# A gated linear recurrence: numerator and denominator of its quotient summed on TensorE

**Trace summary.** The page is one execution under the profiler, slowest core; times in us unless marked ns, Lnnn a source line. Parts: engine busy times, 40 slices in busy tenths (PEclk is TensorE's granted clock), DMA queues, the critical chain, the costliest instruction groups (busy, mean ns, idle before and its releaser), DMA issues. The chain is left out here.

```text
span 1767.3 us, 29911 instructions
## 1 busy us (share of the span) xinstructions
PE 1440.9 (82%) x9238; PEld 1130.4 (64%) x9238; DVE 1106.0 (63%) x2779; ACT 990.0 (56%) x2393; POOL 778.3 (44%) x640
## 2 busy tenths in 40 slices
PE   6889999999999369999968999987822468999882
PEld 5778888888887235555546766665622457788771
DVE  4555666666655667777636343445679776777774
ACT  4766666666666247777663343423467484555442
POOL 3545656665665121111000166641255305777773
PEclk9999999999999679999977899997955558999996
DMA  4111000000000253223123288841000077999996
GB/s 131 49 60 37 1 1 1 1 1 1 1 1 1 71 131 84 69 69 84 30 85 105 80 217 232 219 111 48 1 0 1 0 259 220 240 240 239 231 242 164
DMA packets 91039, 166.06 MB, mean 94 GB/s; under 512 B 11840, under 2 KB 64720, under 8 KB 88592
## 3 DMA queue, kind: packets, MB, share of 16 engines
q1 hardware_dynamic: 67808, 132.35, 24.3%
q0 software_dynamic: 22656, 31.76, 9.6%
q10 hardware_dynamic: 432, 0.20, 0.0%
HBM read 125.51 MB, written 38.23 MB: 93 GB/s over the span
## 5 line engine op out<-in xcount | busy, mean ns | idle before, releaser
L302 POOL TENSOR_TENSOR all_ctx<-all_ctx,A_sin 128x512 f32<-128x512 f32 x128 | 165.5, 1293 | 233.4 <-ACT all_ctx L332 233.4
L841 DVE TENSOR_REDUCE B_negmax<-bank 128x2 f32<-128x512 f32 x256 | 164.6, 688 | 51.2 <-PE bank L763 49.0
L690 ACT ACTIVATE B_pr<-bank 128x512 f32<-128x512 f32 x256 | 147.9, 602 | 72.0 <-PE bank L754 69.9
L331 ACT COPY all_ctx<-bank 64x512 f32<-64x512 f32 x128 | 74.8, 585 | 180.2 <-DVE A_qT L495 177.2
L2336 PE MATMUL bank<-F_t,F_w 128*128 128x128 f32 x1264 | 155.8, 277 | 0.4 <-ACT F_t L2231 0.4
L2336 PEld LDWEIGHTS bank<-F_t,F_w 128*128 128x128 f32 x1264 | 149.2, 194 | 0.8 <-issue 0.8
L2174 POOL DMA_INDIRECT acc<-all_ctx,F_index x79 | 126.5, 1602 | 46.5 <-ACT all_ctx L2250 14.3
L763 PE MATMUL bank<-B_KS,B_QS 128*128 128x256 bf16 x512 | 102.2, 284 | 18.9 <-DMA B_QS<-spread 14.3
L185 PE MATMUL bank<-A_xT_hi,A_wqk_hi 128*128 128x512 f32 x256 | 108.4, 423 | 11.2 <-DVE A_wqk_lo L464 11.2
L754 PE MATMUL bank<-B_QS,B_KS 128*128 128x256 bf16 x512 | 99.6, 278 | 14.7 <-DMA B_QS<-B_shift 10.1
L2167 POOL DMA_INDIRECT all_ctx<-rows,F_index x79 | 78.0, 987 | 71.5 <-DVE F_index L2448 47.8
(11 more groups left out here) (416 smaller groups left out, 4219.0 us busy)
## 6 DMA issues: line engine op xcount, KB each, us to landing
F_w<-in_m_wb SPq DMA_DIRECT2D x79, 514.0 KB, 4.7
C_lines<-in_f_wb SPq DMA_DIRECT2D x18, 608.0 KB, 5.4
BC_up<-in_f_wb SPq DMA_DIRECT2D x14, 608.0 KB, 4.5
spread<-B_part SPq DMA_DIRECT2D x16, 384.0 KB, 2.8
c_acc<-C_zero SPq DMA_DIRECT2D x2, 2304.0 KB
BC_down<-in_f_wb SPq DMA_DIRECT2D x7, 608.0 KB, 5.4
all_ctx<-in_wqk SPq DMA_DIRECT2D x16, 256.0 KB, 3.2
F_w_all<-in_m_w SPq DMA_DIRECT2D x1, 4096.0 KB, 13.5
```

Of the source, the lines that this page charges most:

```text
L302: nc.gpsimd.tensor_tensor(to, to, sin[:, None, :].to_broadcast([P, BG, P]), ALU.mult).then_inc(turned[i], 1)
L690: nc.scalar.activation(pr[h % (2 * HB)][:], s_ps[h % 2][:], ACT.Exp).then_inc(p_ready, 1)
L841: nc.vector.tensor_reduce(negmax[:, :, g], m_ps[g % 2][:], AX.X, ALU.max, negate=True).then_inc(max_ready, 1)
```

**Starting point.**

| | value |
|---|---|
| time, median of 3 runs | 1764.78 us (1764.14 to 1769.53) |
| profiled execution, its own time | 1769.08 us |
| profiled execution, span | 1767.3 us |
| granted clock of TensorE, mean | 0.896 |
| busy: TensorE, VectorE, ScalarE, GpSimd | 82%, 63%, 56%, 44% |
| first and last ScalarE exponential of the recurrence start at | 1299.9 and 1379.1 us |
| last VectorE operation of the stage starts at | 1412.84 us |

**Reference program.**

```python
def _wkv(w, u, k, v):
    def step(carry, kv_t):
        p, q, o = carry
        kt, vt = kv_t
        no = jnp.maximum(o, u + kt)
        A = jnp.exp(o - no)
        E = jnp.exp(u + kt - no)
        y = (A * p + E * vt) / (A * q + E)
        no2 = jnp.maximum(w + o, kt)
        A2 = jnp.exp(w + o - no2)
        E2 = jnp.exp(kt - no2)
        return ((A2 * p + E2 * vt, A2 * q + E2, no2), y)
    ...
x = _layernorm(x + _L1_xattn_ref(16, 128, 256, L1_xattn_w, L1_xattn_u, x, ctx_2048), axis=-1)
```

**Modification.** The sums of the numerator (`old` + `enter`) and of the denominator (`part` + the exponential NEW) are formed on TensorE. For each it multiplies the two summands with the identity, one after the other into the same bank of PSUM, which adds them and turns them into the layout of the rows at once. The VectorE addition `num`, the GpSimd addition `den` and the turning of `y` go. ScalarE reads the logarithm's argument from PSUM, one round later and ahead of the copies of `k` and `v` instead of behind the exponentials. VectorE forms the quotient behind the two scans instead of ahead of them, and subtracts it in the same round. `den_ps` and `num_ps` have one bank each; `enter`, `old` and `part` have two buffers now, `y` has one. On TensorE `gate_logits` stands last in a round instead of first; on ScalarE its copies still stand first. The rounds end one earlier.

```diff
-        for r in range(-1, U + 4):
+        for r in range(-1, U + 3):
...
-        u = r - 4
+        u = r - 3
         return range(u // KC * 2, u // KC * 2 + 2) if exists(u) and u % KC == KC - 1 else ()
...  GpSimd
-                    nc.gpsimd.tensor_tensor(den1[:], ex[i][:, OLD, :, 1:], qs[:, :, 0:P], ALU.mult).then_inc(den1_ready, 1)
-                    pool.wait_ge(den1_ready, r)
-                    reached(pool, off_ready, r - 2)
-                    nc.gpsimd.tensor_tensor(den[i][:], den1[:], ex[i][:, NEW, :, 1:], ALU.add).then_inc(den_ready, 1)
+                    reached(pool, den_made, r - 2)
+                    nc.gpsimd.tensor_tensor(part_[i][:], ex[i][:, OLD, :, 1:], qs[:, :, 0:P], ALU.mult).then_inc(part_ready, 1)
...  ScalarE, behind the copies of xr and ahead of those of k and v
+                if exists(r - 2):
+                    act.wait_ge(den_made, r - 1)
+                    nc.scalar.activation(logd[:], den_ps, ACT.Ln).then_inc(log_ready, 1)
+                    act.wait_ge(log_ready, r - 1)
+                    reached(act, inv_ready, r - 3)
+                    nc.scalar.activation(guess[c][:], logd[:], ACT.Exp, scale=-1.0).then_inc(guess_ready, 1)
...  ScalarE, at the end of the round
-                if exists(r - 1):
-                    i = 1 - c
-                    act.wait_ge(den_ready, r)
-                    nc.scalar.activation(logd[:], den[i][:], ACT.Ln).then_inc(log_ready, 1)
-                    act.wait_ge(log_ready, r)
-                    reached(act, inv_ready, r - 2)
-                    nc.scalar.activation(guess[i][:], logd[:], ACT.Exp, scale=-1.0).then_inc(guess_ready, 1)
...  TensorE
             def work(r, c, g):
-                for n in pairs(r):
-                    gate_logits(n)
+                if exists(r - 2):
+                    pe.wait_ge(part_ready, r - 1)
+                    reached(pe, off_ready, r - 2)
+                    for n in range(BG):
+                        nc.tensor.matmul(den_ps[:, n], part_[c][:, n], ident[:], start=True, stop=False)
+                        m = nc.tensor.matmul(den_ps[:, n], ex[c][:, NEW, n, 1:], ident[:], start=False, stop=True)
+                    m.then_inc(den_made, 1)
+                    pe.wait_ge(old_ready, r - 1)
+                    pe.wait_ge(enter_ready, r - 1)
+                    reached(pe, y_ready, r - 2)
+                    for n in range(BG):
+                        nc.tensor.matmul(num_ps[:, n], enter[c][:, n], ident[:], start=True, stop=False)
+                        m = nc.tensor.matmul(num_ps[:, n], old[c][:, n], ident[:], start=False, stop=True)
+                    m.then_inc(num_made, 1)
...  the turning of k and v stays here
-                if exists(r - 3):
-                    i = 1 - c
-                    pe.wait_ge(y_ready, r - 2)
-                    reached(pe, added, r - 4)
-                    for n in range(BG):
-                        m = nc.tensor.transpose(y_ps[i][:, n], y[i][:, n], ident[:])
-                    m.then_inc(y_turned, 1)
+                for n in pairs(r):
+                    gate_logits(n)
...  VectorE: off, inv and y of unit r - 2 move from ahead of the scans to behind them
-                    nc.vector.tensor_tensor(old[:], ex[i][:, OLD, :, 1:], ps[:, :, 0:P], ALU.mult).then_inc(old_ready, 1)
-                    dve.wait_ge(old_ready, r)
-                    dve.wait_ge(enter_ready, r)
-                    nc.vector.tensor_tensor(num[i][:], old[:], enter[:], ALU.add).then_inc(num_ready, 1)
-                if exists(r - 3):
-                    at = part(X, (r - 3) // KC, i)
-                    dve.wait_ge(y_turned, r - 2)
-                    nc.vector.tensor_tensor(at, at, y_ps[i][:], ALU.subtract).then_inc(added, 1)
+                    reached(dve, num_made, r - 2)
+                    nc.vector.tensor_tensor(old[i][:], ex[i][:, OLD, :, 1:], ps[:, :, 0:P], ALU.mult).then_inc(old_ready, 1)
+                if exists(r - 2):
+                    dve.wait_ge(guess_ready, r - 1)
+                    nc.vector.tensor_tensor(off[:], den_ps, guess[c][:], ALU.mult).then_inc(off_ready, 1)
+                    dve.wait_ge(off_ready, r - 1)
+                    nc.vector.scalar_tensor_tensor(inv[:], off[:], 2.0, guess[c][:], ALU.subtract,
+                                                   ALU.mult).then_inc(inv_ready, 1)
+                    dve.wait_ge(inv_ready, r - 1)
+                    dve.wait_ge(num_made, r - 1)
+                    nc.vector.tensor_tensor(y[:], num_ps, inv[:], ALU.mult).then_inc(y_ready, 1)
+                    at = part(X, (r - 2) // KC, c)
+                    dve.wait_ge(y_ready, r - 1)
+                    nc.vector.tensor_tensor(at, at, y[:], ALU.subtract).then_inc(added, 1)
```

More of the change, by code:

```diff
@@ L1731, in wkv @@
     qs = room.sb("qs", [P, BG, T1])
[L1732 to L1736, removed]
+    enter = [room.sb(f"enter{j}", [P, BG, P]) for j in range(2)]
+    old = [room.sb(f"old{j}", [P, BG, P]) for j in range(2)]
+    part_ = [room.sb(f"part{j}", [P, BG, P]) for j in range(2)]
     logd = room.sb("logd", [P, BG, P])
@@ L1740, in wkv @@
     inv = room.sb("inv", [P, BG, P])
-    y = [room.sb(f"y{j}", [P, BG, P]) for j in range(2)]
+    y = room.sb("y", [P, BG, P])
     norm = RowNorm(nc, room, X, eps, rows=False)
@@ L1744, in wkv @@
     v_ps = [room.ps([P, BG, P]) for j in range(2)]
-    y_ps = [room.ps([P, BG, P]) for j in range(2)]
+    num_ps, den_ps = (room.ps([P, BG, P]) for j in range(2))
     xr_ps, l_ps = room.ps([P, 512]), room.ps([P, 512])
@@ L1751, in wkv @@
     ev_ready, p_ready, q_ready, enter_ready, old_ready = room.sems("ev_ready p_ready q_ready enter_ready old_ready")
-    num_ready, den1_ready, den_ready, log_ready, guess_ready, off_ready, inv_ready, y_ready = room.sems(
-        "num_ready den1_ready den_ready log_ready guess_ready off_ready inv_ready y_ready")
-    y_turned, added = room.sems("y_turned added")
+    part_ready, den_made, num_made, log_ready, guess_ready, off_ready, inv_ready, y_ready = room.sems(
+        "part_ready den_made num_made log_ready guess_ready off_ready inv_ready y_ready")
+    added = room.sem("added")
     share_ready, scaled_ready, mean_made, centred_ready, x_turned, xr_copied, l_made = room.sems(
@@ L1791, in work @@
                     nc.gpsimd.tensor_tensor(ev[:, :, 1:], ex[i][:, ENTER, :, 1:], v[i][:], ALU.mult).then_inc(ev_ready, 1)
-                    reached(pool, num_ready, r - 1)
-                    nc.gpsimd.tensor_tensor(enter[:], ex[i][:, NEW, :, 1:], v[i][:], ALU.mult).then_inc(enter_ready, 1)
+                    reached(pool, num_made, r - 2)
+                    nc.gpsimd.tensor_tensor(enter[i][:], ex[i][:, NEW, :, 1:], v[i][:], ALU.mult).then_inc(enter_ready, 1)
                     pool.wait_ge(q_ready, r)
-                    nc.gpsimd.tensor_tensor(den1[:], ex[i][:, OLD, :, 1:], qs[:, :, 0:P], ALU.mult).then_inc(den1_ready, 1)
-                    pool.wait_ge(den1_ready, r)
-                    reached(pool, off_ready, r - 2)
-                    nc.gpsimd.tensor_tensor(den[i][:], den1[:], ex[i][:, NEW, :, 1:], ALU.add).then_inc(den_ready, 1)
+                    reached(pool, den_made, r - 2)
+                    nc.gpsimd.tensor_tensor(part_[i][:], ex[i][:, OLD, :, 1:], qs[:, :, 0:P], ALU.mult).then_inc(part_ready, 1)
             nc.gpsimd.memset(share[:], 1.0 / D).then_inc(share_ready, 1)
@@ L1831, in work @@
                     act.wait_ge(arg_ready, r + 1)
-                    reached(act, num_ready, r - 1)
-                    reached(act, den_ready, r - 1)
+                    reached(act, old_ready, r - 1)
+                    reached(act, part_ready, r - 1)
+                    reached(act, den_made, r - 1)
                     nc.scalar.activation(ex[c][:, :, :, 1:].rearrange("p k b t -> p (k b) t"),
@@ L1911, in work @@
                 i = 1 - c
[L1912 to L1920, removed]
                 if exists(r - 1):
                     dve.wait_ge(ex_ready, r)
-                    reached(dve, den1_ready, r - 1)
+                    reached(dve, part_ready, r - 1)
                     nc.vector.tensor_tensor_scan(flat(qs), ex[i][:, CARRY].rearrange("p b t -> p (b t)"),
@@ L1930, in work @@
                     dve.wait_ge(p_ready, r)
-                    nc.vector.tensor_tensor(old[:], ex[i][:, OLD, :, 1:], ps[:, :, 0:P], ALU.mult).then_inc(old_ready, 1)
-                    dve.wait_ge(old_ready, r)
-                    dve.wait_ge(enter_ready, r)
-                    nc.vector.tensor_tensor(num[i][:], old[:], enter[:], ALU.add).then_inc(num_ready, 1)
-                if exists(r - 3):
-                    at = part(X, (r - 3) // KC, i)
-                    dve.wait_ge(y_turned, r - 2)
-                    nc.vector.tensor_tensor(at, at, y_ps[i][:], ALU.subtract).then_inc(added, 1)
-                    if i == KC - 1:
-                        h = (r - 3) // KC
-                        dve.wait_ge(added, r - 2)
```

(5 more changed lines are left out.)

**Forecast.** The prediction took VectorE as the bound: about 9 us gained in the loop and 5 at the end, 14 in all, less 10 lost to late guesses, so 4 us less. Forecast 1760.5 us, range 1752 to 1769.

**After the run.** Change in run time: -0.28%.

The changed kernel takes 1764.36 us against 1769.50 us for the kernel before (medians of 20 runs each in the same series). The ratio is 0.9972, with a 95% interval from 0.9960 to 0.9984, so 0.28% faster, about 5 us. The profiled execution took 1763.85 us, its span is 1762.1 us.

What follows compares the result with a forecast made beforehand.

Steps and rivals of the forecast that it cites:

- Step one: VectorE's loop: one addition of 1.55 us per unit goes, about 9 us saved over six full rounds.
- Step two: End of the stage: VectorE's 4.46 us wait for the turned quotient goes with the turning, counted as 5 us gained.
- the losses: Late guess behind the router's work, in two full rounds and the drain: 10 us lost in the likely mix.
- Step three: Router's work ahead of the logarithm: guess some 5 us late in two full rounds and once in the drain.
- the price at the lower clock: Late guesses give back about 10 us if TensorE's clock stays at 0.50, little if it gets 2.4 GHz.
- The products, counted at 2.2 us per sum: TensorE: 16 small products per unit, denominator and numerator 2.2 us each, for which TensorE has room.

Runs made afterwards that it cites:

- second series: The changed kernel timed once more against the kernel before, nothing altered: ratio 0.9986 (0.9970 to 1.0003), stage 126.7 us.

**Why the forecast of about 4 us less held, and which of its steps did not.**

The forecast was 1760.5 us from 1764.78 us (the median of three runs; twenty gave 1769.50), 0.24% less; measured was 0.28% less (0.16% to 0.40%), and 0.14% less (from 0.30% less to 0.03% more) in a second series. Its net came close, but in part by luck: three of its terms were off and partly cancelled, and in the stage that was changed the traces show a gain of 1.6 to 1.8 us only.

**The main cause.** The change takes VectorE's additions for the numerator away, 12.4 us in the stage, and gives nearly all of it back as waits for the guess of 1/den, which grow from 3.5 to 16.3 us. Three of the four waits (3.96, 2.62 and 5.39 us) come where ScalarE copies rows for the router ahead of the logarithm, and TensorE gets to these rows only behind both sums and the turning of k and v. With all router work moved into the last round, the stretch from the first to the last exponentials (the loop) falls from 78.4 to 69.9 us and no wait for the guess is left in it. From VectorE's first scan of q to its last the same move brings 7.0 us, and the two waits that go there are 6.6 of them. The fourth wait, 4.33 us for the last unit, is not the router's alone: 4.0 us stayed with the router's work moved, as the products of a denominator start only when VectorE has read the one before from the single bank. The account of the stage from VectorE's rows: 12.4 less for the additions, 12.8 more waits for the guess, 2.4 more for scans and `gap` operations, 0.6 more for the subtraction, 4.6 less waiting for the turned quotient, 1.0 less for the norm's root at the end; net 2.2 us less, where the stage measured 1.6 to 1.8 us less.

**Step one, the missing addition saves 9 us in the loop because VectorE sets the round: this step failed.** In the kernel before, without this addition alone (the entering part left out), the loop shortened by 1.4 us and the stage by 2.1. VectorE was busy 73.06 of 79.20 us, and yet ScalarE's chain stood right behind it: the wait for the guess rose from 3.5 to 9.4 us, and scans that then fell together with GpSimd's work got longer. The longest of these waits, 4.70 us, came behind the router's work in this kernel too: there ScalarE had waited 3.77 us for the turning of k and v, which stands behind it on TensorE. A busy share of 92% told which engine was ahead, not by how much.

**Step two, 5 us from a shorter end: this step failed in its net.** The wait of 4.46 us for the turned quotient did go. But the end, from the last exponentials on, fell only from 35.1 to 34.2 us, as waits of 5.39 and 4.33 us for the guess came into it; from VectorE's last scan of q on it even grew, from 26.4 to 28.7 us, since the quotients now stand behind the scans. The first of these was in the forecast, booked with the losses; the second was not.

**Step three, the router's work makes the guess late by some 5 us in two full rounds and once in the drain, the rounds that empty the pipeline: its mechanism held, its sum did not.** The waits were 3.96 and 2.62 us in the loop and 5.39 us in the drain, 12.0 in all. But three times 5 us are 15 and not the 10 that were taken off, and 10 was the price at the lower clock, where something between the two clocks was expected; with 15 the forecast's own terms make the kernel 1 us slower. Of the chain (6.7 us of products and turnings, 5.4 of router work, 3.8 of table loads and activations) 7.2, 3.4 and 3.8 us were measured in the first such round. That the place of the copies on ScalarE is only part of it was not seen: with the copies at the end of ScalarE's round the stage took 123.9 us instead of 126.9, and two waits of 2.84 us stayed, since TensorE then waited for the copies ahead of the next denominator.

**The products, counted at 2.2 us per sum: mis-sized.** They were priced by turnings. An fp32 product of 128 columns took 0.43 us at 1.2 GHz, so a sum takes 3.4 us there and 1.79 us at 2.4 GHz. With one product per sum instead of two the stage took 120.8 us instead of 126.9 and 126.7. On the other side the clock rose, from 0.52 to 0.74 over the loop, as the forecast allowed for.

**What stays open.** The stage gained 1.6 to 1.8 us in the traces, 0.10% of the whole. The second ratio contains that, the first does not: its interval starts at 2.8 us. No trace shows another place of gain; the stages ahead of this one, unchanged, scatter by 9.5 us from trace to trace, and 5.1 of the 5.2 us by which the first two profiled spans differ lie there. The kernel before timed against itself gave 1.0004 (0.9992 to 1.0016). On the other side, in all six comparisons of a changed program with the kernel before the whole time came out 0.7 to 3.6 us better than the stage alone would have it, though four of them share one series of that kernel. Whether the rest of the first ratio is scatter or a small effect elsewhere was not settled. Two further runs were not made. One is the kernel before with its router work moved: its VectorE stood idle 6.1 us from the first to the last exponentials, 3.7 of them at the start of the first unit and 1.97 in a wait for the guess, so shorter waits could win some 2 us there, an estimate from these numbers. The other is the changed kernel with two banks for the denominators.

**What to carry to other kernels.**

An operation taken from a busy engine is worth at most the lead that this engine has over the next chain: taking out 12.4 us of VectorE's work alone brought 2.1 us. Before moving a sum to another engine in a software pipeline, list what stands ahead of its first consumer in each in-order queue; here the router's turnings and copies, work with no hurry, stood ahead of the logarithm, and the loop was 7.0 to 8.5 us shorter without them, by the mark at which it is cut. Cut a pipelined stage at the marks of two engines before calling one part of it faster: when an order changes, the parts shift against each other, and only the whole stage compares. A stage that repeats to 0.2 us in the traces settles small changes that whole times, which range over 13 and 16 us in the first series, can't.

**What the runs showed of the hardware.**

A product in fp32 with 128 columns is two records in the trace and took twice as long as a turning of the same shape, 0.22 against 0.11 us at 2.4 GHz. The Trainium skill ("TensorE: Matmul & The Clock Gate", section "Terms") calls the transpose mode 4 times faster for fp32; here the factor is 2.

VectorE's scan took 1.23 us with GpSimd idle and 2.22 us when it started while a GpSimd product was running; GpSimd's next product took 2.10 us instead of 1.17 at the shortest, and VectorE's next scan 2.15 us. The Trainium skill ("SBUF — State Buffer", section "Summary: rules for kernel authors") says that when a VectorE instruction has two inputs in SBUF while a GpSimd instruction reads SBUF, the second to issue is blocked until the first is done; by that rule the scan that started at 1342.82 waits for GpSimd's end at 1343.94 and then takes its 1.2 us, an estimated end of 1345.1, and the trace agrees: it ended at 1345.04.
